# Value products of a deformable attention written channel by channel instead of cell by cell

### What does this kernel compute?

```python
out = gather(y0, x0) * (1 - wy_) * (1 - wx_) + gather(y0, x0 + 1) * (1 - wy_) * wx_ \
    + gather(y0 + 1, x0) * wy_ * (1 - wx_) + gather(y0 + 1, x0 + 1) * wy_ * wx_
...
attn = jax.nn.softmax(jnp.einsum('bgnc,bgckn->bgnk', qf, ks_), axis=-1)
out = jnp.einsum('bgnk,bgckn->bgnc', attn, vs_)
```

### Which lines change?

The product buffer of a half tile, 72 cells x 32 channels per partition, is seen in another order. Before, a cell's 32 channels lie side by side, and the sum over the 36 cells of a head reads elements 32 apart. Now a channel's 36 cells lie side by side for each head: the value multiply keeps its order of elements (cell by cell, channels innermost) and writes each product 36 elements from the one before it, and the sum reads its 36 addends in a row. The key products, which use the same buffer, keep the old order.

```diff
         by_group = self.prod[:].rearrange("p (g n) f -> p g n f", g=2)
+        turned = self.prod[:].rearrange("p n f -> p (n f)").rearrange("p (g f n) -> p g f n", g=2, f=HC)
...
-            nc.vector.tensor_tensor(self.prod[:], cells[:, :, HC:], self.coef.unsqueeze(2).to_broadcast([P, 4 * n, HC]),
-                                    ALU.mult).then_inc(self.weighted, 1)
+
+            by_channel = turned.rearrange("p g f n -> p g n f")
+            values = cells[:, :, HC:].rearrange("p (g n) f -> p g n f", g=2)
+            coef = self.coef.rearrange("p (g n) -> p g n", g=2).unsqueeze(3).to_broadcast([P, 2, 2 * n, HC])
+            nc.vector.tensor_tensor(by_channel, values, coef, ALU.mult).then_inc(self.weighted, 1)
             dve.wait_ge(self.weighted, 2)
             dve.sem_inc(self.got_free[half], 1)
...
-            nc.vector.tensor_reduce(raw, by_group.rearrange("p g n f -> p g f n"), AX.X, ALU.add).then_inc(self.weighted, 1)
+            nc.vector.tensor_reduce(raw, turned, AX.X, ALU.add).then_inc(self.weighted, 1)
```

### What does the profiler show before the change?

One profiled execution on the slowest core, in us unless ns is written; L12 is line 12 of the kernel. 1 busy time (PEld: TensorE's weight loads), 2 busy tenths in 40 slices (PEclk: granted clock), 3 DMA queues, 4 the chain that ended last, 5 costly groups with the idle time before them and its releaser, 6 DMA issues. The chain is left out here.

```text
span 9605.7 us, 93366 instructions
## 1 busy us (share of the span) xinstructions
PE 7489.5 (78%) x25776; PEld 4085.9 (43%) x25776; DVE 5636.4 (59%) x10210; ACT 3120.4 (32%) x9061; POOL 4997.8 (52%) x5164
## 2 busy tenths in 40 slices
PE   8182828267897897769968968698798989889687
PEld 3131313123564443236644423465443456544377
DVE  3466666556798754668986546699855135530331
ACT  3122222121453343115524411354243125534320
POOL 0577777667576674766766747576576002200000
PEclk9596969588898898879979979798799989989855
DMA  1435353634222333432223334222234100000135
GB/s 31 141 106 175 105 174 106 180 104 128 75 76 78 95 110 107 142 108 67 77 88 97 110 107 144 84 77 73 88 108 123 39 19 1 3 1 1 45 106 140
DMA packets 584448, 873.86 MB, mean 91 GB/s; under 512 B 231312, under 2 KB 408504, under 8 KB 580352
## 3 DMA queue, kind: packets, MB, share of 16 engines
q0 software_dynamic: 222912, 609.00, 20.7%
q1 hardware_dynamic: 344384, 250.57, 8.9%
q10 hardware_dynamic: 16640, 8.39, 0.3%
HBM read 781.67 MB, written 85.93 MB: 90 GB/s over the span
## 5 line engine op out<-in xcount | busy, mean ns | idle before, releaser
L640 POOL DMA_INDIRECT att_got<-table,att_rec x4626 | 4462.6, 965 | 2258.1 <-issue 1284.4
L701 DVE TENSOR_REDUCE att_raw<-att_prod 128x64 f32<-128x2304 f32 x256 | 1049.7, 4100 | 26.9
L674 DVE TENSOR_TENSOR att_prod<-att_got,att_ps 128x2304 f32<-128x2304 f32 x256 | 653.5, 2553 | 659.3 <-DMA att_got<-table,att_rec 635.5
L968 PE MATMUL l_ring<-l_img,l_taps 128*128 128x512 f32 (+2 forms) x2160 | 827.7, 620 | 247.9 <-DMA l_taps<-in_l_phase_taps_dram 158.1
L2013 PE MATMUL l3a_ps_s<-l3a_xT 128*128 128x512 f32 x1536 | 792.5, 598 | 25.6 <-PEq L2012 25.6
L2026 PE MATMUL l3a_ps_o<-l3a_E,l3a_xn 128*128 128x512 f32 x1536 | 784.9, 593 | 0.0
L2061 ACT ACTIVATE l3a_E<-l3a_ps_s,l3a_shift 128x512 f32<-128x512 f32 x768 | 527.5, 687 | 601.8 <-ACTq L2060 601.4
L695 DVE TENSOR_TENSOR att_prod<-att_got,att_ps 128x2304 f32<-128x2304 f32 x256 | 653.7, 2554 | 25.3 <-DVE att_ps L690 3.1
L677 DVE TENSOR_REDUCE att_dots<-att_prod 128x72 f32<-128x2304 f32 x256 | 653.1, 2551 | 6.8
L968 PEld LDWEIGHTS l_ring<-l_img,l_taps 128*128 128x128 f32 (+2 forms) x2160 | 344.4, 194 | 731.2 <-issue 540.7
L721 ACT ACTIVATE att_prob<-att_logit,att_top 128x9 f32<-128x9 f32 x512 | 149.9, 295 | 1357.1 <-ACTq L718 1356.4
(11 more groups left out here) (771 smaller groups left out, 13449.7 us busy)
## 6 DMA issues: line engine op xcount, KB each, us to landing
att_got<-table,att_rec POOLq DMA_INDIRECT x4644
l3m_w<-in_l3f_weight_dram SPq DMA_DIRECT2D x32, 1024.0 KB, 7.1
table<-l0b_xt SPq DMA_DIRECT2D x96, 256.0 KB, 5.2
att_rec<-records SPq DMA_DIRECT2D x129, 154.0 KB, 2.4
l_taps<-in_l_phase_taps_dram SPq DMA_DIRECT2D x12, 1344.0 KB, 6.5
records<-l0b_rec SPq DMA_DIRECT2D x12, 1232.0 KB, 12.9
l_taps<-in_l_phase_taps_dram SPq DMA_DIRECT2D x12, 960.0 KB, 5.3
table<-l0a_xt SPq DMA_DIRECT2D x32, 256.0 KB, 3.9
```

Source lines behind the costliest of these rows:

```text
L640: pool.indirect_dma_start(self.got[half][:, at, :], None, self.table, bass.IndirectOffsetOnAxis(ap=self.rec[k][:, row:row + 1].bitcast(U32 ...
L674: nc.vector.tensor_tensor(by_group, keys, q.unsqueeze(2).to_broadcast([P, 2, 4 * K2, HC]), ALU.mult).then_inc(self.scored, 1)
L701: nc.vector.tensor_reduce(raw, by_group.rearrange("p g n f -> p g f n"), AX.X, ALU.add).then_inc(self.weighted, 1)
L968: return nc.tensor.matmul(banks[half][:], taps[m % 2][part, block_row * k + i, :], img[level % 2][part, g, y:y + HALF, xx:xx + W], start=s ...
```

### What were the times without the change?

| | before |
|---|---|
| median of the timed runs | 9609.03 us |
| profiled execution, its own time | 9607.76 us |
| its span in the trace | 9605.7 us |
| TensorE busy | 7489.5 us (78%) |
| VectorE busy | 5636.4 us (59%) |
| GpSimd busy | 4997.8 us (52%) |
| ScalarE busy | 3120.4 us (32%) |
| mean granted TensorE clock | 0.851 |

### Did it help?

The kernel needs nearly the same time, 0.46% more.

The changed kernel takes 9649.52 us (median of 6 runs, 9646.02 to 9653.96), beside 9605.39 us for the kernel before (6 runs); the ratio is 1.0046, 95% interval [1.0034, 1.0059]. It is slower by about 44 us.

A forecast was written before the change was run, and what follows sets the result against it. The prediction held that VectorE's time counts in layer 2's scan (VectorE 277, TensorE 286 of 300 us). 72 pairs at +0.1 us add 7 us to 9609, which gives 9616, yet it forecast 9614 us, range 9560 to 9650.

The forecast's parts named there:

- what the two instructions take: Tile attention, each half tile: sum from 4.10 to 2.55 us, multiply from 2.55 to 4.1 to 4.4, likeliest 4.2.
- another scattered write of the same trace: Corner weights, written 16 bytes apart: 2.20 us for 1152 elements, 1.72 times a run in a row; used to price the multiply.
- the forecast's own sum: Beside layer 2's scan and experts: 72 pairs at +0.1 us each, +7 us, called no measurable change.
- the step from work to time: Of 26 us more work over 256 pairs, only 72 pairs beside scan and experts were held to count: +7 us.
- the other side: Write 144 bytes apart costs nothing: 72 x 1.55 = 112 us go, about 9497 us; faster by over 0.2% had 0.18.
- the later release of the cell buffers: In the tile attention, the cell buffer is released about 1.6 us later; little of that was said to reach the end.

### Why was the prediction right in its costs and wrong in what they are worth?

**The main cause.** The kernel became 44 us slower (ratio 1.0046) because of where the two instructions stand in the scan of layer 2. A pair, here, is the value multiply and the value sum of a half tile; each stands in a step of its own of the scan, where TensorE takes 7.56 us a step when it waits for nothing. The multiply's extra 1.72 us fall into a step that was already longer than that, 8.04 us, and it became 9.94. The 1.55 us that the sum saves made its step shorter than TensorE's, from 8.29 to 6.68 us, and only about what had stood above 7.56 comes back. So TensorE's wait for VectorE's y rose from 12.8 to 24.7 us in the first scan, and VectorE's wait for TensorE's score product from 18.3 to 30.5. With the new order beside the scan alone, 48 of 256 pairs, the whole loss is there: 1.0046. With it everywhere else the kernel took 1.0009 [0.9999, 1.0019] of the time before. With the multiply cut so that its second piece stands beside the sum, the same scattered writes cost 6.99 us a pair and the scans took 1745 us (1743 before, 1789 with the change): it is the place of the work and not its sum.

**Right: what the two instructions take.** The sum was put at 2.55 us, and took 2.549. The multiply was put at 4.1 to 4.4, likeliest 4.2, from another scattered write of the same trace; it took 4.275. The pair's extra work is 0.17 us where 0.1 was expected. So the forecast that the gain is paid back by the multiply held.

**The time.** 9614 us in a range of 9560 to 9650 was forecast as no measurable change; 9649.5 lies at the range's very end, and the change is slower beyond its interval. Slower had been given a chance of 0.24. That the range still holds the time, by half a microsecond, is luck: the forecast's own sum adds 7 us to 9609 (which gives 9616, not 9614), and 44 came.

**Wrong: the step from work to time.** The prediction saw that the scan is where VectorE's time counts, and then priced a pair there by the sum of its two halves: +0.1 us times 72 pairs beside scan and experts, +7 us. With the measured 0.17 us that sum gives only 12 us. The runs price the halves apart; three scans hold 48 pairs. In the three scans the slower multiply costs 85.7 us with the slow sum (1743.4 to 1829.1) and 70.3 with the fast one (1718.8 to 1789.1), out of 48 x 1.72 = 83 us of work. The faster sum gives back 24.6 us with the fast multiply (1743.4 to 1718.8) and 40.0 with the slow one (1829.1 to 1789.1), out of 48 x 1.55 = 74. So 85.7 - 40.0 = 45.7 us remain, though VectorE's busy time in the scans stayed the same (1543.7 and 1541.8 us). Of the 45.7, 39.1 lie in the steps and 6.1 ahead of them, where TensorE's granted clock was lower in two rounds. Ahead of time there was a sign of it: TensorE busy 286 of 300 us in a stretch of the scan says that a step made shorter than TensorE's is not worth its length.

**Wrong too: the other side.** For a write that costs nothing the prediction gave 112 us, every pair beside the scan and the experts at its full 1.55 us. With both instructions at 2.55 us (a kernel that multiplies in the old order and sums in the new, and so adds other products than the reference) the kernel gained 0.76% (interval 0.59 to 0.94), some 73 us. Between the profiled executions it is 63.6 us: 24.6 in the scans, where TensorE's pace is the floor, and 32.9 in the experts, near the full 24 x 1.55 = 37 of the 24 pairs there.

**Right: the later release of the cell buffers is small.** With the new order everywhere but beside the scan, and so with the later release of 208 pairs, the loss was 0.09%, with an interval from -0.01 to 0.19. In the convolutions GpSimd's wait for a buffer rose by 3.2 us in one round and that round by 3.6; that the one made the other is argued. The changed kernel won 5.1 us in the experts and 6.7 in layer 3's attention. How these came about was not tried; they are read from one profiled execution of each kernel.

**Writing far apart cost about the same as reading far apart.** With 0.154 us taken as the fixed part of an instruction (worked out at the end), the traces give 1.71 ns an element for the sum's reads 128 bytes apart, (4.100 - 0.154) / 2304, and 1.79 for the writes 144 bytes apart. The Trainium skill, in "SBUF — State Buffer", section "Door 1: The DMA port swizzle", says that the memory has 16-byte lines and that accesses which cross to a new line pay a penalty; on that view a turned order moves the penalty from one side to the other. The traces agree with that much, for reads and for writes: either takes 1.6 to 1.7 times as long as in a row. What in the memory makes it so, no run here shows.

### What carries over to other kernels?

When a change makes one instruction longer and another shorter by about as much, look whether they stand in the same step of what runs beside them: where two engines pace each other, a longer step costs in full and a shorter one returns only what the other engine leaves (here 70 to 86 us of 83, and 25 to 40 of 74). Before a stride is moved from a read to a write, price the write by one that the trace already has; here it was as dear as the read. And a loss that equals a sum of work (here 256 x 0.17 = 43.5 us, and as much more waiting for gathers) proves nothing until it is found in the stage where it should be.

### What did the runs show of the hardware?

The two pieces of the cut multiply, 1408 and 896 elements, took 2.678 and 1.760 us: (2.678 - 1.760) / 512 = 1.79 ns an element and 0.154 us fixed. That gives 4.28 us for 2304, as measured. With the same 0.154 us, and taking it to hold for the others too, the multiply that writes in a row costs (2.554 - 0.154) / 2304 = 1.04 ns an element, and the corner weights, written 16 bytes apart, (2.20 - 0.154) / 1152 = 1.78. So with 4-byte elements a step of 16 bytes was already as dear as one of 144.
